# First part of an attention phase reordered: gate rows computed behind the first scores, statistics behind the maxima

### Which function is being tuned?

```python
mod = (_silu(L0_c) @ L0_wmod).reshape(L0_c.shape[0], 6, 1, -1)
sa, ca, ga, sb, cb, gb = (mod[:, 0], mod[:, 1], mod[:, 2], mod[:, 3], mod[:, 4], mod[:, 5])
ga = (2 * (ga >= 0) - 1) * jnp.maximum(jnp.abs(ga), 0.25)
gb = (2 * (gb >= 0) - 1) * jnp.maximum(jnp.abs(gb), 0.25)
h = _layernorm(x, axis=-1) * (1 + ca) + sa
x = x + ga * _L0_attn_ref(h, L0_attn_head_dim_mask, L0_attn_w_q, L0_attn_w_k, L0_attn_w_v, L0_attn_w_o)
h = _layernorm(x, axis=-1) * (1 + cb) + sb
x = x + gb * _L0_ffn_ref(h, ...)
```

### Which lines change?

The two products for the four rows move from ahead of the projections to the attention loop's first pass: the first behind the scores of the first half tile, the second behind the projections of group 8. Both use one PSUM bank now. Their weights lie in a region that the keys of the second batch use later, in two loads, and the result lies in the buffers of the residual rows. The bounding by GpSimd, and SyncE's wait for it, follow. The statistics of groups 9 and 10 move behind the first maxima, the mask and the masked output weights ahead of the projections. The wait ahead of the first scores is for the queries of group 0 alone; that for all eight groups stands ahead of the second half.

```diff
+        wmod_rows = region("wmod_rows", [P, 2, HC, 512], F32, d.z_at + 4 * S * 5)
-        row_buf = wmod_sb[0:NB, :, 0:2 * H]
+        row_buf = XR[0:NB, :, :, :].rearrange("p a t h -> p (a t h)")[:, 0:4 * H].rearrange("p (k n) -> p k n", k=2)
...
@@ sync
             for m in range(NG + 3):
                 chunk(m)
-            sp.wait_ge(row_fix, 13)
+            sp.wait_ge(row_copied, 2)
+            sp.wait_ge(row_fix, 11)
             sp.dma_start(d.mod_d.rearrange("o (b k n) -> (o b) k n", b=NB, k=2), row_buf).then_inc(rows_moved, 16)
...
@@ gpsimd
             for m in range(NG + 1):
                 reciprocal_deviation(m)
-            pool.wait_ge(row_fix, 2)
-            bounded(row_buf[:, 0, 0:H], 2)
-            bounded(row_buf[:, 1, H:2 * H], 7)
+            reciprocal_deviation(NG + 1)
+            normalise(NG + 1)
+            pool.wait_ge(row_copied, 1)
+            bounded(row_buf[:, 0, 0:H], 0)
+            pool.wait_ge(row_copied, 2)
+            bounded(row_buf[:, 1, H:2 * H], 5)
             pool.tensor_scalar(row_buf[:, 1, 0:H], row_buf[:, 1, 0:H], 1.0, None, ALU.add).then_inc(row_fix, 1)
-            for m in range(NG + 1, NG + 3):
-                reciprocal_deviation(m)
-                normalise(m)
+            reciprocal_deviation(NG + 2)
+            normalise(NG + 2)
+            rows_low(NG + 1)
             pool.wait_ge(rows_moved, 32)
...
@@ scalar
-            act.wait_ge(mod_mm, 2)
-            act.activation(row_buf[:, 0, :], o_bank[0:NB, :], ACT.Copy).then_inc(row_fix, 1)
-            act.wait_ge(mod_mm, 3)
-            act.activation(row_buf[:, 1, :], y_bank[0:NB, :], ACT.Copy).then_inc(row_fix, 1)
...
-            act.wait_ge(rows_moved, 16)
+            def modulation_row(n):
+                act.wait_ge(mod_mm, n + 2)
+                act.activation(row_buf[:, n, :], o_bank[0:NB, :], ACT.Copy).then_inc(row_copied, 1)
+
+            act.wait_ge(mod_mm, 1)
+            act.wait_ge(w_split, 4)
             for G in range(ALL):
                 m = G + NG
                 exps(G, 0, 0)
                 exps(G, 0, 1)
+                if G == 0:
+                    modulation_row(0)
                 if has_m(m):
                     keys_high(m)
                 high(G, 0, 0, 0, 1)
                 high(G, 0, 0, 1, 1)
                 if has_m(m):
                     values_queries_high(m)
+                if G == 0:
+                    modulation_row(1)
                 high(G, 0, 1, 0, 2)
...
@@ tensor
-            pe.wait_ge(rows_loaded, 16)
-            pe.wait_ge(mod_fix, 2)
-            for n, out in enumerate((o_bank, y_bank)):
-                o = 2 * H + 512 * n
+            def modulation_row(n):
+                if n == 0:
+                    pe.wait_ge(rows_loaded, 32)
+                    pe.wait_ge(mod_fix, 2)
+                else:
+                    pe.wait_ge(row_copied, n)
                 for k in range(HC):
-                    mm = pe.matmul(out[0:NB, :], cT[:, k, :], wmod_sb[:, k, o:o + 512],
+                    mm = pe.matmul(o_bank[0:NB, :], cT[:, k, :], wmod_rows[:, n, k, :],
                                    start=(k == 0), stop=(k == HC - 1))
                 mm.then_inc(mod_mm, 1)
...
                 if c == 0 and h == 0:
                     pe.wait_ge(k_lo_done, NG * (b + 1))
-                    pe.wait_ge(vq_lo_done, 2 * NG if G == 0 else 2 * G + 2)
+                    pe.wait_ge(vq_lo_done, 2 * G + 2)
+                if G == 0 and c == 0 and h == 1:
+                    pe.wait_ge(vq_lo_done, 2 * NG)
...
             scores(0, 0, 0)
             scores(0, 0, 1)
+            modulation_row(0)
             for G in range(ALL):
...
                 scores(G, 1, 0)
                 if has_m(m):
                     values_queries(m)
+                if G == 0:
+                    modulation_row(1)
                 turn(G, 0, 1)
...
@@ vector
             statistics(3)
+            dve.wait_ge(wo_loaded, 32)
+            dve.tensor_copy(mask_f[:], mask_i[:]).then_inc(w_split, 1)
+            dve.wait_ge(w_split, 3)
+            dve.tensor_scalar(wo_masked[:], wo_raw, mask_f[:], None, ALU.mult).then_inc(w_split, 1)
             for i in range(NG):
...
-            dve.wait_ge(wo_loaded, 32)
-            dve.tensor_copy(mask_f[:], mask_i[:]).then_inc(w_split, 1)
-            dve.wait_ge(w_split, 3)
-            dve.tensor_scalar(wo_masked[:], wo_raw, mask_f[:], None, ALU.mult).then_inc(w_split, 1)
-            statistics(NG + 1)
-            statistics(NG + 2)
...
             first_max(0, 0)
             second_max(0, 0)
+            statistics(NG + 1)
+            statistics(NG + 2)
             for G in range(ALL):
```

More of the change, by code:

```diff
@@ L127, in attention_phase @@
         mod_mm, mod_fix, row_fix, rows_moved = sem("mod_mm"), sem("mod_fix"), sem("row_fix"), sem("rows_moved")
+        row_copied = sem("row_copied")
         wo_split = sem("wo_split")
@@ L317, in _ @@
             for m in range(NG + 1, ALL):
-                rows_low(m)
+                if m > NG + 1:
+                    rows_low(m)
                 if has_m(m + 2):
@@ L363, in _ @@
             act.dma_start(w_raw, wqkv).then_inc(w_loaded, 16)
-            act.dma_start(wmod_sb[:, :, 2 * H:6 * H], wm[:, :, 2 * H:6 * H]).then_inc(rows_loaded, 16)
+            act.wait_ge(c_loaded, 16)
+            act.activation(ce[:], cT[:], ACT.Exp, scale=-1.0).then_inc(silu_c, 1)
+            for n in range(2):
+                o = 2 * H + 512 * n
+                act.dma_start(wmod_rows[:, n], wm[:, :, o:o + 512]).then_inc(rows_loaded, 16)
             act.dma_start(wo_raw, wo).then_inc(wo_loaded, 16)
             act.dma_start(mask_i[:], mask).then_inc(wo_loaded, 16)
-            act.wait_ge(c_loaded, 16)
-            act.activation(ce[:], cT[:], ACT.Exp, scale=-1.0).then_inc(silu_c, 1)
             act.wait_ge(w_loaded, 16)
@@ L530, in values @@
                         pe.wait_ge(oT_lo_done, G)
+                    else:
+                        pe.wait_ge(row_copied, 2)
                 for k in range(HALF * h, HALF * h + HALF):
@@ L549, in project @@
                 mm.then_inc(y_mm, 1)
-            pe.wait_ge(row_fix, 2)
             scores(0, 0, 0)
             scores(0, 0, 1)
+            modulation_row(0)
             for G in range(ALL):
```

### What did one profiled run look like?

One profiled execution on the slowest core, in us unless ns is written; L12 is line 12 of the kernel. 1 busy time (PEld: TensorE's weight loads), 2 busy tenths in 40 slices (PEclk: granted clock), 3 DMA queues, 4 the chain that ended last, 5 costly groups with the idle time before them and its releaser, 6 DMA issues. The chain is left out here.

```text
span 1719.0 us, 35718 instructions
## 1 busy us (share of the span) xinstructions
PE 1643.1 (96%) x10888; PEld 1481.4 (86%) x10889; DVE 1079.3 (63%) x2651; ACT 811.7 (47%) x1583; POOL 600.1 (35%) x671
## 2 busy tenths in 40 slices
PE   8899999999999979999888999999999999997998
PEld 7799999999999978888867888888888888886787
DVE  6777787777778767877763444444444444443576
ACT  5556665665655645454423333333333333333453
POOL 3543444344332013555532333333333333332310
PEclk9999999999999989999998999999999999998999
DMA  3234334433445334222223132144133241112992
GB/s 117 87 111 154 123 111 136 137 115 112 145 144 197 140 113 155 76 85 76 78 72 118 55 98 83 53 128 123 61 107 110 89 129 55 56 52 68 252 228 74
DMA packets 109825, 190.02 MB, mean 111 GB/s; under 512 B 14372, under 2 KB 74404, under 8 KB 109484
## 3 DMA queue, kind: packets, MB, share of 16 engines
q1 hardware_dynamic: 80972, 125.39, 22.8%
q0 software_dynamic: 27648, 61.38, 12.5%
q10 hardware_dynamic: 1120, 2.10, 0.3%
HBM read 106.73 MB, written 82.10 MB: 110 GB/s over the span
## 5 line engine op out<-in xcount | busy, mean ns | idle before, releaser
L806 PE MATMUL e_bank<-w_all,e_xT_hi 128*128 x1088 | 355.0, 407 | 0.3 <-issue 0.2
L806 PEld LDWEIGHTS e_bank<-w_all,e_xT_hi 128*128 128x128 f32 x1088 | 195.4, 189 | 38.9 <-issue 1.7
L1439 ACT ACTIVATE e_y<-e_bank,score 128x256 f32<-128x256 f32 x136 | 64.7, 476 | 332.2 <-PE e_bank L33 332.2
L1414 POOL DMA_DIRECT2D e_h<-x_rows x136 | 75.1, 552 | 402.9 <-PE e_bank L788 372.0
L806 PE MATMUL e_bank<-w_all,e_xT_lo 128*128 x544 | 215.1, 395 | 0.0
L849 DVE TENSOR_TENSOR e_prod<-e_silu_g,e_bank 128x512 f32<-128x512 f32 x136 | 93.5, 688 | 178.2 <-PE e_bank L806 178.2
L843 DVE TENSOR_TENSOR e_aT_lo<-e_bank,e_aT_hi 128x512 fp32r<-128x512 f32 x136 | 94.1, 692 | 152.8 <-ACT e_aT_hi L830 152.8
L658 DVE TENSOR_REDUCE bmax<-s_pair 128x1 f32<-128x512 f32 (+1 forms) x192 | 166.4, 867 | 12.0 <-PE s_pair L33 8.6
L396 ACT ACTIVATE pT_hi<-t_pair 128x512 fp32r<-128x512 f32 (+1 forms) x192 | 135.8, 747 | 77.8 <-PE t_pair L520 76.2
L677 DVE TENSOR_TENSOR pT_lo<-t_pair,pT_hi 128x512 fp32r<-128x512 f32 (+1 forms) x192 | 160.2, 862 | 16.1 <-ACT pT_hi L396 14.1
L389 ACT ACTIVATE prob<-s_pair,negmax 128x1024 f32<-128x1024 f32 x128 | 141.5, 1113 | 57.6 <-DVE negmax L670 51.7
(11 more groups left out here) (281 smaller groups left out, 4314.4 us busy)
## 6 DMA issues: line engine op xcount, KB each, us to landing
w_all<-w_parts SPq DMA_DIRECT2D x84, 256.0 KB, 2.7
e_h<-x_rows POOLq DMA_DIRECT2D x136, 130.0 KB, 2.4
w_parts<-piece_hi SPq DMA_DIRECT2D x27, 512.0 KB, 2.6
w_parts<-piece_raw SPq DMA_DIRECT2D x27, 512.0 KB, 3.6
XS<-in_x SPq DMA_DIRECT2D x32, 256.0 KB, 3.0
XR<-in_x SPq DMA_DIRECT2D x32, 256.0 KB, 2.7
x<-XR SPq DMA_DIRECT2D x32, 256.0 KB, 4.4
Z<-x SPq DMA_DIRECT2D x4, 2048.0 KB, 11.7
```

The lines of the kernel that those rows point to most:

```text
L806: mm = pe.matmul(out[:, 0:I], l, w, start=(c == 0 and k == 0), stop=(c == HC - 1 and k == 2))
```

### How long did it take before?

| what | us |
|---|---|
| median of three runs | 1727.96 |
| the profiled execution | 1720.55 |
| its span | 1719.0 |
| TensorE busy over the span | 1643.1 |
| TensorE busy from 20 to 30 us | 10.00 |
| TensorE busy from 30 to 40 us | 9.94 |
| TensorE busy from 40 to 50 us | 6.39 |
| TensorE busy from 50 to 60 us | 7.33 |
| TensorE busy from 60 to 70 us | 10.00 |
| start of the first exponential | 49.21 |
| start of ScalarE's copy of group 8's values | 55.05 |

### Did it help?

Slower: a run takes 0.67% more time than it did.

The changed kernel takes 1739.77 us (median of four runs, 1739.01 to 1741.34) against 1728.12 us for the kernel before (four runs too, 1726.53 to 1730.68): ratio 1.0067, 95% interval 1.005 to 1.0085, so 0.67% or 11.65 us slower.

What follows compares the result with a forecast made beforehand. TensorE was not taken as the bound everywhere; its idling before the attention loop was to decide. The late load moves the weights' split from 61.5 to 72.4 us, 10.9 us longer: 1738.5 us predicted, range 1732 to 1743.

Steps and rivals of the forecast that it cites:

- the landing of the load: First pass: group 11's rows, issued at 64.1 us, land at about 71.4, against 58.5 before and statistics due at 59.25.
- 10.9 us: Split of the transposed weights behind group 11's statistics: 72.4 us instead of 61.5, which later passes do not give back.
- the 4.6 us that it took off ahead of the first exponential: Early path: first exponential at 44.6 us instead of 49.2, without the gate products' 2.42 us wait and two 1.0 us statistics.
- what holds the gates back: First pass: second gate row copied at 53.6 us; GpSimd's first half fits ahead, the rest ends at about 59.6.
- the early gain: Ahead of attention, partly given back as the products still cost TensorE 2.2 us each: mid first pass about 1.8 us earlier.
- the clock behind the wait: TensorE behind the long wait: the forecast named no clock cost, only 10.9 us longer with nothing given back later.
- The strongest other side: Group 11's load lands in time or its wait is hidden: 1726 us; no own chance, within 0.2% had 0.04.

### Why was the prediction right, and which of its steps were not?

**Main cause.** The change put the store of the gate rows 14.5 us later (61.33 us against 46.80), and SyncE issues the load of group 11's rows behind their store. VectorE takes that group's statistics in the middle of the first pass and works through its list in order, so it stood still for 13.63 us, and TensorE for 12.3 us behind it. With that one load issued ahead of the gate rows the kernel took 1725.66 us, as fast as the kernel before on the same chip (1725.56 us, ratio 1.0009, interval 0.9996 to 1.0023). With the load left late and only VectorE's statistics put one pass later it took 1726.67 us (ratio 1.0001). Either end of the chain, undone alone, takes the whole loss away.

**The direction and the size.** The forecast was 1738.5 us, from 1732 to 1743; measured were 1739.77. It held because it followed the order on the engine that issues transfers, and set the landing of the load (51.27 + 7.2 us before) beside the start of the statistics that need it, 59.25 us: there was less than 1 us of slack, and the load was to move by more than ten. The forecast had the store at 59.6, the load issued at 64.1 and landed at 71.4 us; the trace has 61.33, 65.12 and 72.59. Two of its sums are not exact: 10.9 us on top of 1727.96 give 1738.9 and not 1738.5, and the 4.6 us that it took off ahead of the first exponential are more than its own terms, 2.42 and twice 1.0.

**A smaller step that missed: what holds the gates back.** The forecast had GpSimd bound the first half of the gate rows ahead of the second row's copy, so that this copy, at 53.6 us, set the end. In the trace GpSimd itself set it. It had waited until 47.58 us for the statistics of group 9, which the same change puts behind the first maxima, and had normalised that group first. So its first half ran from 51.13 to 55.69 us, past the second copy (54.53 to 55.12 us), and the second half followed without a wait until 61.25. The size of this is small: the second half began 0.65 us behind the end of the copy (55.77 against 55.12), and the copy itself had started 0.9 us later than forecast, together nearly all of the 1.65 us by which the gates ended late. Part of that fell away again, as the load went out 3.8 us behind the store and not 4.5.

**The step that failed: the early gain.** The forecast took 2.4 us off for the two gate products, which the change moves away from ahead of the projections, and let 1.8 us of the whole early gain stand in the middle of the first pass. At the split behind the products the 2.4 us were there (17.66 us against 20.07). But the first exponential was to start at 44.6 us; it started at 46.66 (49.21 before), and by the split of the first weights' second half, 57.75 us against 58.12, only 0.37 us were left. The error was to count the products as pure cost. In both kernels TensorE was slow ahead of them: eight turns from 9.7 us on took 1.95 us, against 1.09 us at 59.56 us with the clock at 1.00. In the kernel before it then ran the products from 11.5 us without a pause, the first in 3.37 us and the second in 1.99, and the matmuls of 256 columns behind them stood 0.12 us apart. Without the products it sat idle for 1.80 us and went on slowly, 0.21 us apart until 21 us, as it did at 78.65 us behind the long wait, where the granted clock had been 0.50. The profile gives 1.00 for the early stretch, so there the slower clock is read from the spacing. With the load early, one otherwise useless matmul in that gap brought the spacing of 0.12 us back, from 13.6 us on, and the first exponential 2.83 us forward, to 44.29 us, next to the 44.6 of the forecast. The Trainium skill, "TensorE: Matmul & The Clock Gate", section "What's actually happening", says that the default state is the throttled one and that activity releases it. The traces agree here: TensorE started slow in both kernels, and was at 0.12 us only from 17.12 us on behind the products, and in the changed kernel, without them, not before 21 us.

**A term that was missing: the clock behind the wait.** The forecast added 10.9 us at the split behind the statistics and let it stand. There the delay was 12.05 us, as the rows landed 1.2 us later than forecast, and at the end of attention it was 14.15 us, 2.1 us more. With the wait filled by useless matmuls the granted clock stayed 1.00, and from the statistics of group 11 to the end of attention it took 564.99 us instead of 566.60. So at least 1.6 of the 2.1 us are clock that a long wait costs on top of itself. The forecast missed the loss of the early gain and this term; both made attention end later, and that the time still fell within 1.3 us of the forecast is in part luck, as the measured difference came out smaller than attention's.

**What made the time's difference smaller is open.** The measured difference, 11.65 us, is less than the 14.15 us by which attention ends later, and the two profiled executions differ by more, 19.8 us, of which 5.6 lie behind attention. The interval of the ratio reaches from 8.6 to 14.7 us and so holds both, and the part behind attention varies by some microseconds by itself. No step of the change is needed for these gaps, and none was shown.

**The strongest other side.** That the wait would hide behind scores and projections, at 1726 us, did not happen: TensorE finished one set of scores, at 62 us, and the next in its order was the turn that waits. With the load early the kernel did take 1725.66 us, near the time that this branch named, but by coincidence: the branch meant 1.8 us less than the kernel before, which on that chip took 1725.56.

### What carries over to other kernels?

When a piece of work moves later, list everything that stands behind it in the order of the engine that issues the transfers, and compare the new landing of each with the first use of it in the order of the engine that uses it; with less than a microsecond of slack, as here, a load 13.9 us later put the split behind it 12.05 us later. The remedy was a change of place and not more speed: a load put ahead of the wait, or its first use behind the work that does not need it. And work that TensorE does at the start, while it is slow, may be paying for itself: look at the spacing of the matmuls behind it before counting it as saved.

### What did the runs show of the hardware?

The recorded clock does not tell every slow stretch. In the four kernels that had the 1.80 us gap (the changed one, those with the load early and with the statistics later, and that with the long wait filled) the matmuls of 256 columns behind it stood 0.21 us apart while the granted clock read 1.00. Three of these executions sped up at 21 to 22 us and one at 17.4 us, with the same instructions up to there. The first exponential started at 46.66 to 47.12 us in the three and at 45.09 in the one.

A wait of 2.21 us for the second exponentials was followed by a granted clock of 0.50 (58 to 60 us) in the execution with the load early and one more matmul in the early gap, and of 0.59 in the one with the long wait filled; with the load early alone, with the statistics later, and in the kernels before and after, it was followed by 1.00. The instructions around that wait are the same in all kernels but the one before. Which of the two happens was not explained.

The part behind attention, which no experiment touched, took, in one execution each, from 1094.0 us (1719.0 - 625.04, the kernel before) to 1102.0 us (1737.9 - 635.87, the long wait filled), with 1097.9, 1099.4, 1099.6 and 1100.5 us in the others, in no order that follows the edits. Changes of 2 us in the first part are thus seen in a trace and not in the time.
